# Feed-forward weights loaded after four batches' projections, their maxima and rounding moved into the attention loop

## The edit

The five loads of the feed-forward weights go from SyncE's queue, where they stood before the loads of x for batches 5 to 7, to ScalarE's queue behind its work for projections 0 to 3. The load of the mask goes behind the projection weights and the first transposed copy of x. The two maxima over the gate and up weights leave VectorE's loop of projections 0 to 3, and that over the down weights leaves projection 4; all three are now taken in the first attention step, behind heads 3, 6 and 9. The 14 rounding instructions on ScalarE leave projections 5 to 7 for single heads of attention steps 0, 1 and 6. The loop over steps 1 to 6 on ScalarE becomes step 1, a loop over 2 to 5, and step 6.

```diff
+    ROUND_AT = [(0, 13), (0, 14), (0, 15)] + [(1, h) for h in (2, 4, 6, 10, 12, 14)] + [(6, h) for h in (2, 4, 6, 10, 12)]
...
             ctx_load(sp, 3)
+            x_load(5)
...
-            for g, w in enumerate((w_gate, w_up)):
-                sp.dma_start(wgu_rows[:, g, 0:IC - 1],
-                              w[0:(IC - 1) * P].rearrange("(c p) e -> p c e", p=P)).then_inc(ffn_w_in, 16)
-                sp.dma_start(wgu_rows[0:ILAST, g, IC - 1], w[(IC - 1) * P:I]).then_inc(ffn_w_in, 16)
-            sp.dma_start(wd_rows[:], w_down.rearrange("(c p) i -> p c i", p=P)).then_inc(ffn_w_in, 16)
-
-            for b in range(5, B):
-                x_load(b)
+            x_load(6)
+            x_load(7)
             w_load(sp, 3, Wo)
...
         def _(act):
+            w_load(act, 1, Wk)
             ctx_load(act, 0)
-            w_load(act, 1, Wk)
             w_load(act, 2, Wv)
-            act.dma_start(mask_u8[:], mask_full.rearrange("b (c p) s -> p (b c) s", p=P)).then_inc(mask_in, 16)
...
             xt_copy(0, 0)
+            act.dma_start(mask_u8[:], mask_full.rearrange("b (c p) s -> p (b c) s", p=P)).then_inc(mask_in, 16)
             weight_copy(2)
...
             pairs(act, 0, 3, project_and_mask)
+            for g, w in enumerate((w_gate, w_up)):
+                act.dma_start(wgu_rows[:, g, 0:IC - 1],
+                              w[0:(IC - 1) * P].rearrange("(c p) e -> p c e", p=P)).then_inc(ffn_w_in, 16)
+                act.dma_start(wgu_rows[0:ILAST, g, IC - 1], w[(IC - 1) * P:I]).then_inc(ffn_w_in, 16)
+            act.dma_start(wd_rows[:], w_down.rearrange("(c p) i -> p c i", p=P)).then_inc(ffn_w_in, 16)
...
-            act.wait_ge(ffn_w_in, 80)
-            project(5, 1, 2, pieces=(0, 3, 5))
+            project(5, 1, 2)
             max_copy(0, 0, True)
-            project(6, 0, 3, ahead=False, pieces=(5, 8, 10))
-            project(7, 1, 3, ahead=False, pieces=(10, 12, 14))
+            project(6, 0, 3, ahead=False)
+            project(7, 1, 3, ahead=False)
...
                     exp(b, h, first)
                     for what, of, _ in at_head(ACT_AT, h, b, p, first, ahead):
                         other(what, of, first)
+                    if isinstance(b, int) and (b, h) in ROUND_AT:
+                        round_weights(ROUND_AT.index((b, h)))
...
             with dve.Fori(0, 2) as i:
...
                 project(i * 2 + 1, 1, i)
                 mask_sums(i * 2 + 1)
-                weight_amax(i)
...
             project(4, 0, 2, heads=range(0, 4))
-            chain.step(dve.tensor_reduce(w_amax[:, 2 * IC:], wd_rows[:], axis=AX.X, op=ALU.max, apply_absolute_value=True))
-            chain.step(dve.tensor_scalar(w_scale[:], w_amax[:], 1.0 / QMAX, None, ALU.mult))
-            dve.reciprocal(w_inv[:], w_scale[:]).then_inc(w_scaled, 1)
             project(5, 1, 2, st=False, heads=range(4, 8))
...
                         maxima(b + 1, 1 - p, h, bank_b[:, h % 4])
+                        if first and h in (3, 6, 9):
+                            weight_amax(h // 3 - 1)
```

More of the change, by code:

```diff
@@ L580, in xt_copy, with project @@
                 act.activation(xn_t[:, p], bank_b[:, p], ACT.Copy).then_inc(xn_t_ready, 1)
-            def project(b, p, j, ahead=True, pieces=(0, 0, 0)):
+            def project(b, p, j, ahead=True):
                 for w, done in enumerate((q_done, k_done)):
@@ L588, in project @@
                     act.activation(parts[:, p, w, HI[w]], bank_a[:, w], ACT.Copy).then_inc(hi_done, 1)
-                    if w == 0:
-                        round_weights(pieces[0], pieces[1])
                 for w in range(2):
@@ L599, in project @@
                     xt_copy(b + 2, p)
-                round_weights(pieces[1], pieces[2])
             for n in range(2):
@@ L617, in _, with round_weights @@
             weight_pieces += [(wd_rows[:, c], 2 * IC + c, P) for c in range(EC)]
[L619 to L624, removed]
+            def round_weights(i):
+                rows, n, r = weight_pieces[i]
+                act.wait_ge(w_scaled, 1)
+                act.activation(rows, rows, ACT.Identity, scale=w_inv[0:r, n:n + 1], bias=magic[0:r]
+                               ).then_inc(w_rounded, 1)
             def mask_biases(b):
@@ L704, in _ @@
             step(0, 0, first=True)
-            pairs(act, 1, 6, step)
+            step(1, 1)
+            pairs(act, 2, 5, step)
+            step(6, 0)
             step(7, 1, ahead=False)
@@ L822, in weight_amax @@
                 dve.wait_ge(ffn_w_in, 80)
[L823 to L827, removed]
+                if g == 2:
+                    chain.step(dve.tensor_reduce(w_amax[:, 2 * IC:], wd_rows[:], axis=AX.X, op=ALU.max,
+                                                 apply_absolute_value=True))
+                    chain.step(dve.tensor_scalar(w_scale[:], w_amax[:], 1.0 / QMAX, None, ALU.mult))
+                    dve.reciprocal(w_inv[:], w_scale[:]).then_inc(w_scaled, 1)
+                else:
+                    chain.then(dve.tensor_reduce(w_amax[:, g * IC:g * IC + IC - 1], wgu_rows[:, g, 0:IC - 1],
+                                                 axis=AX.X, op=ALU.max, apply_absolute_value=True))
+                    chain.then(dve.tensor_reduce(w_amax[0:ILAST, g * IC + IC - 1:g * IC + IC], wgu_rows[0:ILAST, g, IC - 1],
+                                                 axis=AX.X, op=ALU.max, apply_absolute_value=True))
             chain.step(dve.memset(w_amax[:], 1.0))
@@ L839, in _ @@
             with dve.Fori(0, 2) as i:
-                chain.loop(i, 8)
+                chain.loop(i, 6)
                 project(i * 2, 0, i)
```

## What the kernel has to compute

```python
def _weight_fake_quant(w):
    scale = jnp.max(jnp.abs(w), axis=1, keepdims=True) / QMAX
    return jnp.clip(_ste_round(w / scale), -QMAX - 1.0, QMAX) * scale
...
q, k, v = layernorm(x) @ Wq.T, ctx @ Wk.T, ctx @ Wv.T       # split into 16 heads
p = softmax(where(masks, q @ k.T / sqrt(D), -inf))
x = x + tanh(g_xattn) * ((p @ v) @ Wo.T + bo)
xq = act_fake_quant(layernorm(x), clip_x)                   # one scale for the whole tensor
h = act_fake_quant(silu(xq @ wq(w_gate).T) * (xq @ wq(w_up).T), clip_down)
x = x + tanh(g_ffn) * (h @ wq(w_down).T)
```

## Where the time went without the edit

| | |
|---|---|
| time of the profiled execution | 297.3 us |
| its span | 295.5 us |
| busy PE, DVE, ACT, POOL | 236.4, 220.8, 176.0, 123.6 us |
| chain that ended last: PE, DVE, issue, DMA, ACT | 43%, 23%, 11%, 8%, 5% |
| 22 to 48 us: PE and DVE busy, DMA share, GB/s | 22.61 and 20.74 of 26 us, 0.97, 280 |
| 48 to 80 us: PE and DVE busy, DMA share, GB/s | 27.81 and 21.90 of 32 us, 0.71, 175 |
| 97 to 115 us: the same | 17.62 and 14.63 of 18 us, 0.45, 90 |

### Its profile

How to read it: one execution, slowest core, us unless ns; L and a number is a source line. 1 busy time by engine, 2 the same in 40 slices (tenths; PEclk the granted TensorE clock), 3 DMA queues, 4 the chain that set the end, 5 groups by cost and what they waited for, 6 DMA issues and landing times.

```text
span 295.5 us, 6533 instructions
## 1 busy us (share of the span) xinstructions
PE 236.4 (80%) x1784; PEld 158.9 (54%) x1788; DVE 220.8 (75%) x468; ACT 176.0 (60%) x327; POOL 123.6 (42%) x210
## 2 busy tenths in 40 slices
PE   1699788889977999999999999999850688837642
PEld 1588676767744665756566675755430333215431
DVE  2579778775574879697988979798337399997994
ACT  1326376375585757666676667576932487839810
POOL 3276644532361125354452615253304795420543
PEclk9999979999997999999999999999995599995998
DMA  7839799983335553435455555000000000000224
GB/s 237 224 72 339 213 270 265 243 191 108 109 106 111 106 111 76 103 77 109 75 108 107 108 107 108 1 1 3 1 6 0 0 0 2 0 0 0 74 71 143
DMA packets 29734, 29.45 MB, mean 100 GB/s; under 512 B 5136, under 2 KB 26384, under 8 KB 29712
## 3 DMA queue, kind: packets, MB, share of 16 engines
q1 hardware_dynamic: 26832, 27.87, 37.9%
q10 hardware_dynamic: 2880, 1.31, 1.7%
HBM read 20.65 MB, written 8.39 MB: 98 GB/s over the span
## 4 chain that ended last, share of the span: by engine, by line
PE 43%; DVE 23%; issue 11%; DMA 8%; ACT 5%; POOL 4%; SPq 3%; DVEq 1%; ACTq 0%; POOLq 0%
PE bank_o L1275 6%; PE bank_a L1258 6%; PE bank_b L1245 5%; PE bank_m L1301 5%; DMA x_rows<-in_x 4%; DVE neg_max L793 4%; PE bank_a L1167 4%; DVE arena L1070 4%; PE bank_b L1398 2%; PE bank_o L1178 2%; PE bank_m L1283 2%; DMA big<-in_ctx 2%; PE bank_m L1291 2%; DVE h_max L1030 2%; DVE x_rows L892 2%
## 5 line engine op out<-in xcount | busy, mean ns | idle before, releaser
L793 DVE TENSOR_REDUCE neg_max<-bank_b 128x2 f32<-128x512 f32 x112 | 73.9, 679 | 12.7 <-PE bank_b L1245 12.6
L654 ACT ACTIVATE big<-bank_a 128x512 f32<-128x512 f32 x128 | 69.8, 589 | 15.8 <-PE bank_a L1258 15.2
L1258 PE MATMUL bank_a<-big 98*128 98x256 bf16 x256 | 49.5, 276 | 3.3 <-DMA big<-max_parts 1.8
L1245 PE MATMUL bank_b<-big 96*128 96x256 bf16 x224 | 43.3, 274 | 0.0
L1275 PE MATMUL bank_o<-big,v_cur 128*32 128x256 f32 x512 | 34.9, 391 | 0.8 <-ACT big L654 0.8
L1167 PE MATMUL bank_a<-arena,w_t 128*128 128x256 f32 x128 | 31.6, 397 | 0.5 <-DVE resid L804 0.5
L474 POOL CAST max_parts<-max_f 8x256 bf16<-8x256 f32 x16 | 6.5, 404 | 58.1 <-ACT max_f L612 50.6
L1258 PEld LDWEIGHTS bank_a<-big 98*128 98x128 bf16 x256 | 21.5, 98 | 13.6 <-ACT big L654 3.1
L1167 PEld LDWEIGHTS bank_a<-arena,w_t 128*128 128x128 f32 x128 | 24.9, 203 | 4.1 <-DVE resid L804 0.8
L447 POOL TENSOR_TENSOR arena<-resid,arena 128x512 bf16<-128x512 f32 x16 | 18.4, 1160 | 19.7 <-ACT arena L593 19.7
L1245 PEld LDWEIGHTS bank_b<-big 96*128 96x128 bf16 x224 | 21.8, 98 | 3.3
(11 more groups left out here) (161 smaller groups left out, 472.0 us busy)
## 6 DMA issues: line engine op xcount, KB each, us to landing
qk_parts<-arena SPq DMA_DIRECT2D x8, 768.0 KB, 5.3
big<-qk_parts SPq DMA_DIRECT2D x32, 192.0 KB, 3.8
big<-qk_parts SPq DMA_DIRECT2D x32, 128.0 KB, 4.0
x_rows<-in_x SPq DMA_DIRECT2D x8, 256.0 KB, 5.2
big<-qk_parts SPq DMA_DIRECT2D x32, 64.0 KB, 4.0
out<-x_rows SPq DMA_DIRECT2D x8, 256.0 KB, 2.2
big<-in_ctx SPq DMA_DIRECT2D x7, 256.0 KB, 6.6
wd_rows<-in_L_ffn_w_down SPq DMA_DIRECT2D x1, 704.0 KB, 9.0
```

What stands on the lines that cost most here:

```text
L654: act.activation(p_buf[:, h % HH], bank_a[:, h % 2].rearrange("p (c s) -> p c s", c=QC), ACT.Exp, scale=SCALE).then_inc(exp_done, 1)
L793: dve.tensor_reduce(neg_max[:, p, :, h], bank.rearrange("p (c s) -> p c s", c=QC), axis=AX.X, op=ALU.max, negate=True).then_inc(max_done, 1)
L1245: done = mm(to, q_st[0:KR, p, h, c * P:(c + 1) * P], k_st[0:KR, p, h], start=True, stop=not masked)
L1258: done = mm(to, k_st[0:KM, p, h, k * P:(k + 1) * P], q_st[0:KM, p, h], start=True, stop=not masked)
```

## A guess before measuring

The prediction took TensorE, broken by a few waits, to bound the kernel up to 83 us. Its terms, 6.6 - 1 - 1.5 - 1.3 = 2.8 us won, led to a forecast of 293.4 us, range 289.0 to 297.2 us.

## Measured

Run time went up by 2.5%.

The kernel became slower: 303.16 us median (301.51 to 303.76, 10 runs) against 296.38 us for the kernel before beside it, a ratio of 1.0248 with a 95% interval of 1.0211 to 1.0284. The profiled execution after took 302.2 us, its span is 300.4 us, 4.9 us longer than that of before.

The account below looks back on a forecast made before the run.

Parts of the forecast that it names:

- the context load that no longer stands behind the weights: Projections: TensorE's 2.84 us idle for the context and about 0.5 and 0.9 us of slower work after it, 4.2 us won.
- the maxima of the gate and up weights: Projections: TensorE's 1.70 us wait behind the second of these maxima on VectorE goes, 1.70 us won.
- The 0.73 us of the down weights: Projections: TensorE's wait behind VectorE's maximum over the down weights goes, 0.73 us won.
- I give back 1 us: Projections, around 42 to 52 us: the moved weight loads contend with stores and stacked loads, 1 us lost.
- the 2.84 us wait that it took away: Projections: TensorE idles 2.84 us for the next context; the transposes and projection behind it run 0.5 and 0.9 us longer.
- 2.8 us were charged for the maxima and the rounding: Attention: 1.5 us lost to about 5.5 us of VectorE work in step 0, 1.3 us to 8.2 us on ScalarE.
- an attention that hides nothing: Slower case: VectorE's 5.5 us and half of ScalarE's 8.2 us stand against 6.6 us won, 3 us lost, 299.6 us.
- the sum of 2.8 us: Whole kernel: net gain forecast, 6.6 us won less 1, 1.5 and 1.3 us lost.

Follow-up runs that it names:

- the start order of before: The changed kernel with the first four DMAs of ScalarE's queue in the old order (context, Wk, Wv, mask at once): 303.14 us.

## Looking back

### Why the prediction was wrong

The main cause of the slowdown: the 2.1 MB of feed-forward weights were moved into the stretch of 43 to 60 us, in which the DMA engines already had the projections' stores and stacked loads to move, and there they held up the store that projection 5 waits for: it took 13.46 us, and 6.8 us with the loads put back. TensorE lost 3.9 us by waiting for it and 2.3 us by half the clock behind that wait. With the loads put back where they were (the load of x for batch 5 behind them again), and everything else of the change kept, the kernel took 296.61 us instead of 303.16 us, no longer different from before (ratio 1.0023, interval 0.9989 to 1.0057).

Where the two profiles drift apart, by the start of the same TensorE instruction (after minus before). An early score is one of the masked scores of batch 0 that the projection steps of batches 4 to 7 compute. The gains and losses add up to the 4.9 us; each says where the profiles differ, not what it would bring alone.

| start of | before, us | after, us | difference, us | what the step before it brought |
|---|---|---|---|---|
| first projection | 15.09 | 15.89 | +0.80 | lost 0.80, first load of x later |
| projection 4 | 46.32 | 42.68 | -3.64 | won 4.44, no wait for the context |
| first early score | 48.71 | 46.92 | -1.79 | lost 1.85, wait for ScalarE's copy of Wo |
| V of projection 4 | 53.20 | 49.91 | -3.29 | won 1.50, no maxima of the weights |
| score behind K of projection 5 | 61.58 | 62.18 | +0.60 | lost 3.9, wait for the store |
| projection 6 | 66.93 | 69.82 | +2.89 | lost 2.3, half clock |
| attention | 83.57 | 86.46 | +2.89 | nothing |
| end | 295.5 | 300.4 | +4.9 | lost 2.0, attention and feed-forward |

- **The gains came in at the forecast size, in part by luck.** The forecast was 4.2 us from the context load that no longer stands behind the weights, and the profile shows 4.44; it was 1.70 us from the maxima of the gate and up weights, and the profile shows 1.50. But with the loads put back, ahead of that context load as before, projection 4 started 29.08 us behind the first, against 31.23 us before and 26.79 us after the change: 2.15 of the 4.44 us stayed. The context landed at about the same time as before (TensorE went on at 37.77 and 37.96 us); TensorE came to it 0.9 us later, waited 1.78 us instead of 2.84 us, and the clock behind it was 1.00 (37 to 43 us) instead of 0.72 (38 to 43 us). The 1.50 us, too, belongs in part to the longer wait ahead of it, which gave VectorE time: with the loads put back TensorE still waited 0.95 us at that place, without any maxima of the weights there. The 0.73 us of the down weights was won: with the loads put back that wait is gone. In the changed kernel the longer wait at the same place hides it.
- **The step that failed is "the weights, now loaded around 42 to 52 us, contend with stores and stacked loads there: I give back 1 us".** The start of the loads (42.98 us) and whom they meet were right, though the last landed at about 59 us; the price was 3.9 us of waiting and 2.3 us of half clock. The store of batch 3 took 13.46 us with the loads in flight, and 6.8 us with the loads put back, where the eight stores took 4.1 to 7.2 us. The prediction names no row for its 1 us. The profile before gave a DMA share of 0.97 over 22 to 48 us and of 0.71 as the average over 48 to 80 us, and that average hides two levels (us, PE, PEld, DVE, ACT, POOL, clock, DMA share, GB/s; kernel before):

```profile
37.00:52.00 15.00, 12.59 (x60) 10.54 (x60) 12.15 (x25) 10.30 (x19) 6.66 (x13) 0.89 1.05 268
52.00:66.00 14.00, 12.52 (x79) 10.27 (x79) 10.37 (x19) 7.45 (x15) 5.75 (x9) 1.00 0.91 222
66.00:81.00 15.00, 13.74 (x77) 11.00 (x78) 8.57 (x20) 8.87 (x18) 4.49 (x6) 1.00 0.39 107
```

  Until 66 us there is hardly any room, and behind it there is. The same rows of the kernel with the loads put back show the target stretch without the weights, and those of the changed kernel with them:

```profile
43.00:60.00 17.00, 15.49 (x93) 12.79 (x92) 12.56 (x24) 8.82 (x17) 7.90 (x16) 1.00 1.08 279
```

```profile
43.00:60.00 17.00, 12.01 (x68) 9.44 (x66) 9.74 (x19) 6.25 (x13) 6.80 (x13) 1.00 1.10 310
```

  The stretch was full before anything was added. The Trainium skill ("DMA: Bandwidth & Descriptors", "Issuing engines are not separate DMA queues") says that DMAs started by different engines run on the same 16 DMA engines and interleave; the traces agree: ScalarE's loads landed after 10.0 to 14.0 us and SyncE's store beside them after 13.46 us. With the loads on SyncE's own queue, behind the store of batch 3, the loss moved on to the store of batch 4, which took 11.65 us, and the kernel took 300.92 us. With either queue it is mainly the bytes, and when they are moved, that cost.
- **What followed the wait was left out of the sum.** Behind the 4.63 us wait TensorE ran at a granted clock of 0.50 for 4.6 us, 1.2 instead of 2.4 GHz: from the first score to projection 6 it took 7.64 us, and with the loads put back 5.36 us. The forecast counted such a stretch as won behind the 2.84 us wait that it took away, but none behind a new one.
- **A further term was missing.** ScalarE issues the five loads between its own instructions, 42.98 to 46.0 us in its timeline, ahead of the copy of the output weights; TensorE's first early score waits 2.34 us for that copy, where it waited 0.50 us before. With the loads issued by SyncE behind the store of batch 3 the same wait is 1.36 us, so the issuing is worth about 1 us, as an estimate; that the rest is TensorE arriving earlier is argued, not shown.
- **The attention was sized about right.** 2.8 us were charged for the maxima and the rounding there; from the first matmul of the attention to the end the changed kernel took 2.0 us longer than before. With both left out and the loads as changed the kernel took 299.85 us, and 3.6 us less than the changed kernel over that part of its profile (3.3 us by the medians). The 3.3 to 3.6 us are what the work costs; only 2.0 us are seen because the kernel before had lost some 2 us in its first attention step: behind a 1.81 us wait its clock stood at 0.54 from 91.7 to 95.4 us, and the changed kernel keeps 1.00 there. That step took 15.40 us before, 15.55 us after, and 13.36 us with the moved work left out. The slow stretch was the luck of that execution, as far as the profiles show: with the loads put back, TensorE waited 1.80 us at the same place, and its clock stayed at 1.00.
- **The one way to a slowdown that was named was another.** It was given as an attention that hides nothing, 299.6 us. The slowdown came from the loads. A slip beside it: the sum of 2.8 us taken off 296.64 us gives 293.8 us, not the 293.4 us forecast.

Not tried: the loads behind the projections' stores, where the DMA share before was 0.39. Whether 2.1 MB from there would still land before the maxima need it, without holding up the stores of the last batches, stays open.

### What to carry to other kernels

A bulk load taken off a critical queue has to land somewhere else: before a price is set on it, cut the DMA share of the target stretch into pieces about as short as the transfer itself (here the loads took 10 to 14 us, the pieces 14 to 17 us), and look at which transfers with a waiting reader are in flight there. A load whose reader comes much later is better kept out of such a stretch; on either of the two queues it took time from the stores here. And a new wait of a few microseconds ahead of TensorE is to be priced with the slow clock that may come behind it, here 2.3 us on top of 4.63 us.

### What the runs showed of the hardware

- The slow clock behind a wait, granted clock by stretch: after 4.63 us without a matmul 0.50 for 4.6 us, although TensorE was busy all of that time; after 3.22 us, with the loads behind the store, 0.50 for 5.4 us; after 1.81 us in the attention of the kernel before 0.54 for 3.7 us. But not every wait was followed by it. At the same place in the attention, with the loads put back, the wait was 1.80 us and the clock 1.00 from 88.8 to 92.5 us; the 1.78 us wait for the context in the same kernel was followed by 1.00 as well. The 2.34 us wait for ScalarE's copy was followed by 1.00 in the changed kernel (46.9 to 51 us), and with the start order of before 2.35 us at that place by 0.62 (46.5 to 51 us). The length of the wait alone did not tell which. The same 16 matmuls behind the wait in the attention, in the kernel before and with the loads put back:

```profile
91.71 1.70 PE L1275 MATMUL bank_o<-big,v_cur 128*32 128x256 f32 x16
```

```profile
88.85 1.07 PE L1278 MATMUL bank_o<-big,v_cur 128*32 128x256 f32 x16
```

- A store of 768 KB landed after 4.1 us at best, that of batch 3 after 6.8 us without the weights beside it and after 13.46 us beside 2.1 MB of loads that had been issued on the other queue up to 3.7 us earlier.
